# The order of work in the slots of a windowed attention, and of its last output units

## The chip, the cores and the metric

One Trainium2 chip, 8 cores, each with its own share of the tokens and no exchange between them. The metric is the time of the slowest core in microseconds, as the median of several runs. One further execution was recorded by the profiler; its rows are quoted below.

## The reference

The input x is (2, 4096, 2048). It is normalized, and the result xn goes through an attention and a feed-forward network side by side:

```python
xn = _layernorm(x, axis=-1)
x = x + attn(xn) + ffn(xn)            # attn returns xn + out
# attn: h = rmsnorm(xn); Q, K, V = h @ W.T + h @ A.T @ B.T / 16, 16 heads of 128; RoPE on Q and K
valid = (j <= i) & (j >= i - 512 + 1)
attn = softmax(Q @ K.T / sqrt(128) + mask)
out = (attn @ V) @ wo.T + low rank
# ffn: up and gate of fwht(xn * SU) / 64, silu(gate) * up, fwht over 8192, down to 2048
```

## The kernel before

Each core has 1024 tokens of one sequence and the 512 before them. It keeps the activations transposed in SBUF in bf16; the weights stream through four slots of `war` (1 MB each), loaded by GpSimd's queue in the order of `LOADS`, each when `consumed` says that its slot is free.

After a first stage (normalization, the 32 projection units of head group 0, the first step of the transform for the feed-forward part) come 128 **slots**. Slot S serves one attention item, a head `hh` of a group `hg` of four heads and a tile `qt` of 128 queries against 640 keys, and one **unit** that fills TensorE while the softmax runs: in slots 0 to 95 `project(32 + S)` for the next head group (16 matmuls of 512 columns and a low-rank one; per group 20 units of Q and K, which are rotated, then 12 of V), in slots 96 to 127 an output unit k = S - 96 (12 matmuls, over heads 0 to 11, for output columns `og` and token tile `tt`).

The item's steps, by engine:

- TensorE `scores` (L694, L696) into one of two banks `psc`, `turn_probs` (five transposes, L706) into one of two banks `ptv`, `mix`, the product with V (L714), into the same bank
- VectorE `soft_first` (mask and maximum, L1038), `soft_second` (reciprocal L1044, multiplication L1046)
- ScalarE `exponent` (L1341), `turned` (copy of the transposes, L1348), `mixed` (copy of the product, L1355)

A unit lands in one of two banks `pj`. V is copied by ScalarE (L1332). Q and K are multiplied with cosines by VectorE (`rope_first`, L1001), copied crosswise by ScalarE (L1318, L1319), multiplied with sines and added by VectorE (`rope_second`, L1006, L1009). An output unit is added to an accumulator by VectorE (`add_first`, L1137); the accumulators are x scaled by GpSimd (L601) before.

Each engine works through its own list strictly in the order written, and semaphores join them. TensorE's slot is turning (S-1), scores (S), unit, product (S-1). The waits: scores(S) for exponent(S-2), turning(I) for the multiplication of I and for `mixed(I-2)`, product(I) for `turned(I)`; at the first item of a head group scores wait for the last V copy (`a_v`). `mixed(0)` waits for `d_x1s`, the end of the stores of the transform to `x1scr`, as it overwrites their source.

After the slots come two low-rank units (L782) over all heads, and 32 **last units** (four matmuls over heads 12 to 15, L794, and a low-rank one, L796), added by VectorE (L1151), stored to `base` by SP's queue (L529), in order of `og`, within it `tt`. Among its adds VectorE makes four block sums (L1145) of the reloaded transform, which SP's queue loads (L525) once the last product with V is done (`t_av` 128). The base stores stand behind that load in the queue. The feed-forward stage follows: `u_open` and its companions in 33 rounds (L801), then the down projection (L912).

Of the kernel before, what the change touches and what calls it, by code (L numbers as in the profile page):

```python
# [9 lines left out]
AF = mybir.ActivationFunctionType  # L10
# [4 lines left out]
NF = 16  # L15
# [104 lines left out]
def build_nc():  # L120
# [21 lines left out]
    with es:  # L142
# [217 lines left out]
        def consumed(w):  # L360
# [11 lines left out]
            if kind == "ob":  # L372
                return t_o2, 16 * a + 16
# [55 lines left out]


# [63 lines left out]
        def prog_sync(sy):  # L494
# [116 lines left out]
        def prog_tensor(t):  # L611
# [135 lines left out]

            for S in range(128):
                if S >= 1:
                    turn_probs(S - 1)  # L750
                scores(S)
                if S < 96:
                    project(32 + S)
                else:
                    k = S - 96
                    og, tt = divmod(k, 8)
                    if tt == 0:
                        wait_load(("oa", og, 0))
                        wait_load(("oa", og, 1))
                    if k == 0:  # L760
                        t.wait_ge(a_v, 47)
                    elif k == 1:
                        t.wait_ge(a_v, 48)
                    else:
                        t.wait_ge(v_o1, k - 1)
                    if og == 0:
                        t.wait_ge(a_ao, 64 + 4 * tt + 4)
                    for d in range(12):
                        mm = t.matmul(pj[k % 2], ao_at(d, tt * 128, 128),  # L769
                                      wslot(("oa", og, d // 8))[:, (d % 8) * 512:(d % 8 + 1) * 512],  # L770
                                      start=(d == 0), stop=(d == 11))
                    mm.then_inc(t_o1, 1)
                if S >= 1:
                    mix(S - 1)
            turn_probs(127)
            mix(127)

            t.wait_ge(a_ao, 128)
            for s in range(2):
                t.wait_ge(v_o1, 31 + s)  # L780
                for d in range(NF):
                    mm = t.matmul(pj[s], loraA(d), ao_at(d, s * 512, 512), start=(d == 0), stop=(d == 15))  # L782
                mm.then_inc(t_so, 1)
            for k in range(32):
                og, tt = divmod(k, 8)
                w = ("ob", og // 2, 0)
                if k % 16 == 0:
                    wait_load(w)
                if k < 2:
                    t.wait_ge(a_so, 2)  # L790
                else:
                    t.wait_ge(v_o2, k - 1)
                for d in range(4):
                    t.matmul(pj[k % 2], ao_at(12 + d, tt * 128, 128),  # L794
                             wslot(w)[:, ((og % 2) * 4 + d) * 512:((og % 2) * 4 + d + 1) * 512], start=(d == 0), stop=False)
                t.matmul(pj[k % 2], s1o[:, tt * 128:(tt + 1) * 128], lb[:, og * 512:(og + 1) * 512],  # L796
                         start=False, stop=True).then_inc(t_o2, 1)
# [10 lines left out]
            def u_open(n):  # L808
# [3 lines left out]
                else:  # L812
                    t.wait_ge(a_exp, 128)
# [750 lines left out]
```

## Time and profile before

| | us |
|---|---|
| median of 3 runs (lowest 2168.01, highest 2453.78) | 2168.28 |
| span of the profiled execution, core 0, the slowest | 2166.8 |
| spans of the other seven cores | 2157.3 to 2166.4 |
| TensorE busy (10146 matmuls) | 2015.4, 93% |
| VectorE busy | 1085.3, 50% |
| ScalarE busy | 724.4, 33% |
| GpSimd busy | 96.6, 4% |
| matmuls on the chain that ended last | 84% |

The span goes from the first to the last instruction of a core; the runs' time also holds what lies around it. Busy is the sum of an engine's instructions. TensorE's matmuls overlap in its pipeline and their ends are modelled, so neighbours that follow each other look busy throughout, and the distance between two starts tells more. "Idle before" is the time in which the engine did nothing ahead of the row, with what ended it. PEld is the load of a stationary operand, which runs ahead of its matmul.

### The profile page before, as it was taken

To read this page: it belongs to the slowest core of one execution; us is meant where nothing else is said; L and a number is where in the kernel's file an instruction comes from. 1 tells how busy PE (TensorE), PEld (TensorE's weight loads), DVE (VectorE), ACT (ScalarE), POOL (GpSimd) and SP (SyncE) were. 2 spreads that over 40 slices of the span, in tenths; PEclk is the share of its full clock that TensorE was granted. 3 is DMA by queue.
4 is the path that set the end of the run, shared out by engine and by line. 5 is a ranking of instruction groups with operands and counts; after the bars stand their busy time and mean duration, and the time that the engine had idled before them with its cause. 6 is when DMAs were issued, how large, how long until landed. Compare 5 with 4: busy or idle time off the path is not lost.

```text
span 2166.8 us, 30817 instructions; the slowest of 8 cores (2157.3 to 2166.8 us)
## 1 busy us (share of the span) xinstructions
PE 2015.4 (93%) x10146; PEld 956.8 (44%) x10344; DVE 1085.3 (50%) x1984; ACT 724.4 (33%) x1283; POOL 96.6 (4%) x162
## 2 busy tenths in 40 slices
PE   4779799999998999899999999999999499999998
PEld 2333355455454443344444444444444144444443
DVE  6544664563663554545557656655765694010101
ACT  4453365565564441233333333333333000000000
POOL 2000000000001100000000000000000000000000
PEclk9979899999999999999999999999999799999999
DMA  9433421321514446945548545745545846656561
GB/s 248 84 78 78 94 43 21 59 40 21 79 30 119 96 69 163 188 78 88 88 78 166 88 79 97 156 79 87 90 78 87 244 78 114 119 106 127 97 135 41
DMA packets 48809, 211.80 MB, mean 98 GB/s; under 512 B 7504, under 2 KB 7888, under 8 KB 29072
## 3 DMA queue, kind: packets, MB, share of 16 engines
q0 software_dynamic: 20864, 134.75, 39.6%
q1 hardware_dynamic: 27792, 75.07, 11.4%
q8 instruction: 89, 1.46, 0.3%
q14 instruction: 64, 0.52, 0.1%
HBM read 315.18 MB, written 29.36 MB: 159 GB/s over the span
## 4 chain that ended last, share of the span: by engine, by line
PE 84%; DVE 6%; issue 4%; DMA 3%; ACT 2%; SPq 0%; DVEq 0%; ACTq 0%
PE sc L801 28%; PE pj L678 11%; PE sc L912 10%; PE tv L801 7%; PE pj L670 7%; PE tv L912 5%; PE pj L912 5%; PE tv L706 2%; PE tv L714 1%; PE pj L874 1%; ACT tmp L1341 1%; DMA xq<-xs 1%; DVE sc L1038 1%; DMA yq<-zscr 1%; PE pj L794 1%
## 5 line engine op out<-in xcount | busy, mean ns | idle before, releaser
L678 PE MATMUL pj<-hreg,war 128*128 128x512 bf16 x1273 | 298.3, 388 | 0.5 <-issue 0.2
L678 PEld LDWEIGHTS pj<-hreg,war 128*128 128x128 bf16 x1280 | 125.3, 100 | 150.4 <-issue 13.0
L801 PE MATMUL sc<-yq,war 128*128 128x512 bf16 x752 | 175.0, 379 | 0.8
L670 PE MATMUL pj<-war,hreg 128*128 128x512 bf16 x764 | 173.0, 379 | 0.4 <-issue 0.3
L1262 DVE TENSOR_TENSOR ao<-sc,mx 128x512 f32<-128x512 f32 x16 | 11.0, 688 | 321.2 <-PE sc L912 321.2
L1038 DVE CUSTOM_DVE_ANT_0 sc<-sc,mx 128x640 f32<-128x640 f32 x128 | 106.6, 832 | 114.4 <-PE sc L696 114.4
L912 PE MATMUL sc<-war,hreg 128*128 128x512 bf16 x351 | 129.0, 382 | 0.6
L1185 DVE SCALAR_TENSOR_TENSOR tmp<-sc,wu_s,ao 128x512 bf16<-128x512 f32 x96 | 71.9, 749 | 108.1 <-ACT ao L1428 62.4
L801 PE MATMUL sc<-yq,mx 128*128 128x512 bf16 x501 | 120.0, 379 | 0.6
L801 PEld LDWEIGHTS sc<-yq,war 128*128 128x128 bf16 x768 | 75.1, 98 | 90.6
L1341 ACT ACTIVATE tmp<-sc,smax_s 128x640 bf16<-128x640 f32 x128 | 101.7, 794 | 32.9 <-DVE smax_s L1038 28.2
L1428 ACT ACTIVATE ao<-sc,wu_s 128x512 f32<-128x512 f32 x96 | 65.4, 681 | 140.3 <-PE sc L801 140.3
L670 PEld LDWEIGHTS pj<-war,hreg 128*128 128x128 bf16 x768 | 73.3, 98 | 86.8 <-issue 1.7
L912 PE MATMUL sc<-war,yq 128*128 128x512 bf16 x249 | 85.0, 381 | 26.8 <-DVE hreg L1204 26.7
L1434 ACT COPY ao<-sc 128x512 f32<-128x512 f32 x96 | 56.3, 586 | 154.4 <-PE sc L801 154.4
L1348 ACT COPY tmp<-tv 128x640 bf16<-128x640 bf16 x128 | 88.6, 692 | 46.3 <-PE tv L706 43.5
L769 PE MATMUL pj<-war,ao 128*128 128x512 bf16 x372 | 89.6, 387 | 0.6
L1006 DVE TENSOR_TENSOR tmp<-tmp,rop 128x512 bf16<-128x512 bf16 x80 | 55.2, 690 | 61.4 <-ACT tmp L1319 61.4
L706 PE MATMUL tv<-identb_s,tmp 128*128 128x128 bf16 x640 | 57.1, 220 | 26.1 <-DVE tmp L1046 21.6
L1355 ACT CAST ao<-tv 128x128 bf16<-128x128 f32 x96 | 25.5, 266 | 158.2 <-PE tv L714 148.2
L801 PEld LDWEIGHTS sc<-yq,mx 128*128 128x128 bf16 x512 | 50.1, 98 | 60.4
L912 PE MATMUL sc<-war,xq 128*128 128x512 bf16 x219 | 68.8, 381 | 0.4
(243 smaller groups left out, 3331.2 us busy)
## 6 DMA issues: line engine op xcount, KB each, us to landing
war<-wupT POOLq DMA_DIRECT2D x32, 1024.0 KB, 9.9
war<-wgT POOLq DMA_DIRECT2D x32, 1024.0 KB, 9.7
war<-wdT POOLq DMA_DIRECT2D x32, 1024.0 KB, 10.3
hreg<-xs SPq DMA_DIRECT2D x8, 1024.0 KB, 9.0
war<-wqT POOLq DMA_DIRECT2D x8, 1024.0 KB, 10.6
war<-wkT POOLq DMA_DIRECT2D x8, 1024.0 KB, 16.2
war<-wvT POOLq DMA_DIRECT2D x8, 1024.0 KB, 9.5
out<-ao SPq DMA_DIRECT2D x32, 256.0 KB, 3.7
```

The costliest lines, as they stand in the source:

```text
L670: t.matmul(bank, h_at(seg, d, (i % 4) * 128, 128), wslot(("v", hg, d // 8))[:, (d % 8) * 512:(d % 8 + 1) * 512], start=(d == 0), stop=False)
L678: t.matmul(bank, wslot(w)[:, d * 256 + (i % 2) * 128: d * 256 + (i % 2) * 128 + 128], h_at(seg, d), start=(d == 0), stop=False)
L706: mm = t.transpose(ptv[I % 2].bitcast(BF16)[:, k * 128:(k + 1) * 128], ebuf[I % 2][:, k * 128:(k + 1) * 128], identb_s)
L769: mm = t.matmul(pj[k % 2], ao_at(d, tt * 128, 128), wslot(("oa", og, d // 8))[:, (d % 8) * 512:(d % 8 + 1) * 512], start=(d == 0), stop=(d ...
L801: mm = t.matmul(bank, left[:, d * 128:(d + 1) * 128], right[:, d * 512:(d + 1) * 512], start=(first and d == 0), stop=(d == 7), skip_group ...
L912: mm = t.matmul(dbank[tt], zplace[ztile[16 * q + tile]][:, tt * 128:(tt + 1) * 128], wslot(w)[:, ((j % 2) * 4 + q) * 512:((j % 2) * 4 + q ...
L1038: v.tensor_tensor_reduce(psc[I % 2][:, 0:640], psc[I % 2][:, 0:640], mx[:, mc:mc + 640], -1.0, BIG, ALU.add, ALU.min, smax_s[:, (I % 2) * ...
L1185: v.scalar_tensor_tensor(u_at(n, oh, th * 512, 512), bank, wu_s[:, 2 * n + oh: 2 * n + oh + 1], part, op0=ALU.mult, op1=ALU.add).then_inc( ...
L1341: s.activation(ebuf[I % 2], psc[I % 2][:, 0:640], AF.Exp, bias=smax_s[:, p:p + 1], scale=-1.0, accum_out=smax_s[:, p + 1:p + 2]).then_inc( ...
L1348: s.copy(atbuf[I % 2], ptv[I % 2].bitcast(BF16)[:, 0:640]).then_inc(a_at, 1)
L1428: s.activation(out, bu["A"], AF.Identity, scale=wu_s[:, 2 * n + oh: 2 * n + oh + 1]).then_inc(a_su, 1)
L1434: s.copy(out, bg["A"]).then_inc(a_sg, 1)
```

## The change

In TensorE's slot the order becomes scores (S), unit, turning (S-1), product with V (S-2). VectorE and ScalarE follow: VectorE takes the unit of the slot before at the head of its slot (`rope_first` or `add_first`), then the reduction; ScalarE copies the transposes of S-2, then the product of S-3. The wait for the last V copy of a head group moves from `scores` to `mix`. After slot 127 the low-rank unit is made by halves of the tokens, in the banks `psc`, and the last units are taken by halves of the tokens: first tiles 0 to 3 for all four `og`, then tiles 4 to 7. The first half begins before products 126 and 127 are done. The base stores follow the new order, and the weight slots of the last units come free after 24 and 32 of them instead of 16 and 32. The computation is the same.

```diff
@@ def consumed(w):
-                return t_o2, 16 * a + 16
+                return t_o2, 24 + 8 * a
@@
+        def o2_of(k):
+            half, r = divmod(k, 16)
+            og, j = divmod(r, 4)
+            return half, og, 4 * half + j
@@ prog_sync
-            for og in range(4):
-                for tt in range(8):
-                    sy.wait_ge(v_o2, 8 * og + tt + 1)
-                    sy.dma_start(out=base_d[tt * 128:(tt + 1) * 128, og * 512:(og + 1) * 512],
-                                 in_=acc_at(tt, og)).then_inc(d_bs, 16)
+            for k in range(32):
+                half, og, tt = o2_of(k)
+                sy.wait_ge(v_o2, k + 1)
+                sy.dma_start(out=base_d[tt * 128:(tt + 1) * 128, og * 512:(og + 1) * 512],
+                             in_=acc_at(tt, og)).then_inc(d_bs, 16)
@@ scores(I)
-                    t.wait_ge(a_v, 12 * (hg + 1))
@@ mix(I)
                 t.wait_ge(a_at, I + 1)
+                if I % 32 == 0:
+                    t.wait_ge(a_v, 12 * (hg + 1))
@@ prog_tensor: out_first(k) is the old output unit; new are
+            def out_rank(half):
+                if half == 0:
+                    t.wait_ge(a_exp, 127)
+                    t.wait_ge(a_ao, 112)
+                else:
+                    t.wait_ge(a_exp, 128)
+                    t.wait_ge(a_ao, 128)
+                for d in range(NF):
+                    mm = t.matmul(psc[half][:, 0:512], loraA(d), ao_at(d, half * 512, 512), start=(d == 0), stop=(d == 15))
+                mm.then_inc(t_so, 1)
+
+            def out_last(k):
+                half, og, tt = o2_of(k)
+                w = ("ob", og // 2, 0)
+                if half == 0 and tt == 0 and og % 2 == 0:
+                    wait_load(w)
+                t.wait_ge(v_o1, 32) if k < 2 else t.wait_ge(v_o2, k - 1)
+                for d in range(4):
+                    t.matmul(pj[k % 2], ao_at(12 + d, tt * 128, 128),
+                             wslot(w)[:, ((og % 2) * 4 + d) * 512:((og % 2) * 4 + d + 1) * 512], start=(d == 0), stop=False)
+                if k % 16 == 0:
+                    t.wait_ge(a_so, half + 1)
+                t.matmul(pj[k % 2], s1o[:, tt * 128:(tt + 1) * 128], lb[:, og * 512:(og + 1) * 512],
+                         start=False, stop=True).then_inc(t_o2, 1)
@@ the loop over slots
             for S in range(128):
-                if S >= 1:
-                    turn_probs(S - 1)
                 scores(S)
                 if S < 96:
                     project(32 + S)
                 else:
...
+                    out_first(S - 96)
                 if S >= 1:
-                    mix(S - 1)
+                    turn_probs(S - 1)
+                if S >= 2:
+                    mix(S - 2)
+            out_rank(0)
             turn_probs(127)
+            mix(126)
+            for k in range(4):
+                out_last(k)
             mix(127)
+            for k in range(4, 16):
+                out_last(k)
+            out_rank(1)
+            for k in range(16, 32):
+                out_last(k)
@@ u_open(0)
                     t.wait_ge(a_exp, 128)
+                    t.wait_ge(a_so, 2)
@@ prog_vector
             for S in range(128):
-                U = 32 + S
+                U = 31 + S
+                if 32 <= U < 128 and is_rope(U):
+                    rope_first(U)
+                if S >= 97:
+                    add_first(S - 97)
                 soft_first(S)
-                if U <= 128 and is_rope(U - 1):
-                    rope_second(U - 1)
+                if U < 128 and is_rope(U):
+                    rope_second(U)
                 soft_second(S)
...
+            add_first(31)
@@ prog_scalar
-            for S in range(130):
+            def low_rank_out(k):
+                s.wait_ge(t_so, k + 1)
+                s.activation(s1o[:, k * 512:(k + 1) * 512], psc[k][:, 0:512], AF.Identity, scale=rowmask[3]).then_inc(a_so, 1)
+
+            for S in range(128):
                 if S >= 2:
-                    mixed(S - 2)
-                if 1 <= S <= 128:
-                    turned(S - 1)
+                    turned(S - 2)
+                if S >= 3:
+                    mixed(S - 3)
                 if S <= 96:
                     after_unit(31 + S)
-                if S < 128:
-                    exponent(S)
...
+                exponent(S)
+            turned(126)
+            mixed(125)
+            turned(127)
+            low_rank_out(0)
+            mixed(126)
+            mixed(127)
+            low_rank_out(1)
```

## Rows read from the trace of the kernel before

**Rows 1.** Table of windows, core 0: busy us (instructions) per engine, TensorE clock, DMA share, GB/s
```profile
264.00:345.00 81.00, 79.60 (x491) 41.03 (x497) 53.52 (x120) 51.86 (x104) 1.90 (x4) 1.00 0.32 48
712.00:828.00 116.00, 106.42 (x707) 57.00 (x720) 60.82 (x149) 55.30 (x120) 7.93 (x9) 1.00 0.35 63
828.00:882.00 54.00, 45.81 (x205) 18.03 (x207) 29.04 (x41) 2.60 (x5) 1.58 (x3) 0.97 0.99 230
882.00:1683.00 801.00, 795.43 (x3630) 362.09 (x3703) 472.99 (x737) 292.68 (x475) 33.85 (x64) 1.00 0.59 100
```

**Rows 2.** Timeline of 228 to 262 us: start, us, engine, line, operation; idle before and releaser
```profile
238.57 0.69 PE L706 MATMUL tv<-identb_s,tmp 128*128 128x128 bf16 x5 [3.90 <-DVE tmp L1046]
...
252.20 0.27 ACT L1355 CAST ao<-tv 128x128 bf16<-128x128 f32 x1 [10.05 <-DMA x1scr<-yq]
...
256.47 0.69 PE L706 MATMUL tv<-identb_s,tmp 128*128 128x128 bf16 x5 [2.83 <-DVE tmp L1046]
```

**Rows 3.** Timeline of the weight loads of TensorE, 262 to 300 us
```profile
263.85 3.17 PEld L678 LDWEIGHTS pj<-hreg,war 128*128 128x128 bf16 x16
...
268.54 3.17 PEld L678 LDWEIGHTS pj<-hreg,war 128*128 128x128 bf16 x16
```

**Rows 4.** Timeline of 385 to 412 us, across the change of head group
```profile
388.04 0.48 PEld L714 LDWEIGHTS tv<-tmp,xq 128*128 128x128 bf16 x5
...
392.54 0.48 PEld L714 LDWEIGHTS tv<-tmp,xq 128*128 128x128 bf16 x5
...
395.37 0.22 PE L696 MATMUL sc<-yq 128*128 128x128 bf16 x1 [1.90 <-ACT yq L1332]
...
405.64 0.58 ACT L1318 CAST tmp<-pj 64x512 bf16<-64x512 f32 x1
...
406.92 0.69 DVE L1006 TENSOR_TENSOR tmp<-tmp,rop 128x512 bf16<-128x512 bf16 x1 [0.76 <-ACT tmp L1319]
...
408.83 0.69 DVE L1001 TENSOR_TENSOR xq<-pj,rop 128x512 bf16<-128x512 f32 x1
```

**Rows 5.** Timeline of 688 to 722 us, where the output units begin
```profile
689.84 0.22 PE L696 MATMUL sc<-xq 128*128 128x128 bf16 x1
...
695.37 10.16 POOL L601 TENSOR_SCALAR hreg<-hreg,onep_s,nmr_s 128x2048 f32<-128x2048 f32 x5
...
698.91 6.80 DVE L1046 TENSOR_SCALAR tmp<-tmp,smax_s 128x640 bf16<-128x640 bf16 x1
...
705.97 0.69 PE L706 MATMUL tv<-identb_s,tmp 128*128 128x128 bf16 x5 [6.53 <-DVE tmp L1046]
...
706.99 5.19 PE L769 MATMUL pj<-war,ao 128*128 128x512 bf16 x12
...
712.01 0.44 PE L714 MATMUL tv<-tmp,yq 128*128 128x128 bf16 x5
...
715.43 0.44 PE L714 MATMUL tv<-tmp,yq 128*128 128x128 bf16 x5
```

**Rows 6.** Timeline of 750 to 762 us, slots with output units
```profile
754.82 0.44 PE L706 MATMUL tv<-identb_s,tmp 128*128 128x128 bf16 x5 [0.29 <-DVE tmp L1046]
...
755.75 0.83 DVE L1038 CUSTOM_DVE_ANT_0 sc<-sc,mx 128x640 f32<-128x640 f32 x1 [0.59 <-PE sc L696]
...
758.35 0.68 DVE L1137 TENSOR_TENSOR hreg<-hreg,pj 128x512 f32<-128x512 f32 x1
...
758.69 0.44 PE L706 MATMUL tv<-identb_s,tmp 128*128 128x128 bf16 x5 [0.29 <-DVE tmp L1046]
```

**Rows 7.** Timeline of TensorE, 828 to 884 us: tail and first feed-forward matmul
```profile
828.83 0.44 PE L706 MATMUL tv<-identb_s,tmp 128*128 128x128 bf16 x5 [0.29 <-DVE tmp L1046]
...
840.99 1.02 PE L794 MATMUL pj<-war,xq 128*128 128x512 bf16 x4 [0.93 <-ACT rop L1422]
...
882.16 1.89 PE L801 MATMUL sc<-yq,war 128*128 128x512 bf16 x8
```

**Rows 8.** DMAs issued from 830.5 to 831.5 us: size, us from issue to landing
```profile
yq<-x1scr SPq DMA_DIRECT2D x1, 4096.0 KB, 26.2
```

More of the change, by code:

```diff
@@ L746, in prog_tensor, with out_first @@
                         first_transform(1, 4 * (u - 24) + k)
+            def out_first(k):
+                og, tt = divmod(k, 8)
+                if tt == 0:
+                    wait_load(("oa", og, 0))
+                    wait_load(("oa", og, 1))
+                if k < 2:
+                    t.wait_ge(a_v, 47 + k)
+                else:
+                    t.wait_ge(v_o1, k - 1)
+                if og == 0:
+                    t.wait_ge(a_ao, 64 + 4 * tt + 4)
+                for d in range(12):
+                    mm = t.matmul(pj[k % 2], ao_at(d, tt * 128, 128),
+                                  wslot(("oa", og, d // 8))[:, (d % 8) * 512:(d % 8 + 1) * 512],
+                                  start=(d == 0), stop=(d == 11))
+                mm.then_inc(t_o1, 1)
+            def out_rank(half):
+                if half == 0:
+                    t.wait_ge(a_exp, 127)
+                    t.wait_ge(a_ao, 112)
+                else:
+                    t.wait_ge(a_exp, 128)
[16 more added lines that the diff above has]
+                         start=False, stop=True).then_inc(t_o2, 1)
             for S in range(128):
-                if S >= 1:
-                    turn_probs(S - 1)
                 scores(S)
@@ L768, in prog_tensor @@
[L768 to L772, printed above, removed]
+                    out_first(S - 96)
                 if S >= 1:
-                    mix(S - 1)
+                    turn_probs(S - 1)
+                if S >= 2:
+                    mix(S - 2)
@@ L775, in prog_tensor @@
+            out_rank(0)
             turn_probs(127)
+            mix(126)
+            for k in range(4):
+                out_last(k)
             mix(127)
[L778 to L797, printed above, removed]
+            for k in range(4, 16):
+                out_last(k)
@@ L1147, in prog_vector @@
             for k in range(32):
-                og, tt = divmod(k, 8)
+                half, og, tt = o2_of(k)
                 v.wait_ge(t_o2, k + 1)
@@ L1408, in prog_scalar @@
                         first_transform(1, 4 * (u - 25) + k)
-            for S in range(130):
+            def low_rank_out(k):
+                s.wait_ge(t_so, k + 1)
+                s.activation(s1o[:, k * 512:(k + 1) * 512], psc[k][:, 0:512], AF.Identity, scale=rowmask[3]).then_inc(a_so, 1)
+            for S in range(128):
                 if S >= 2:
-                    mixed(S - 2)
-                if 1 <= S <= 128:
-                    turned(S - 1)
+                    turned(S - 2)
+                if S >= 3:
+                    mixed(S - 3)
                 if S <= 96:
                     after_unit(31 + S)
-                if S < 128:
-                    exponent(S)
-            for k in range(2):
-                s.wait_ge(t_so, k + 1)
-                s.activation(s1o[:, k * 512:(k + 1) * 512], pj[k], AF.Identity, scale=rowmask[3]).then_inc(a_so, 1)
+                exponent(S)
[6 more added lines that the diff above has]
+            low_rank_out(1)
             def snapshot_u(n, k, oh, bank_step, out):
```

33 lines of the change are left out of this document (8 added, 25 removed).

## Prediction

> **What bounds the kernel now.** I read the table of windows first. In the three stages that hold most of the time TensorE is busy nearly without a break: 79.60 of 81 us in the slots that project, 795.43 of 801 us in the feed-forward stage, both at a granted clock of 1.00. In the slots that carry output units it is 106.42 of 116 us, in the tail 45.81 of 54 us, there with the DMA engines at 0.99 [rows 1]. So only TensorE's own time counts, and what can be won lies where it waits. A busy share hides short waits, because matmul ends are modelled; the distance between the same step of two neighbouring slots does not, so I read slot lengths from the timeline. A slot with a projection of Q or K takes 4.69 us [rows 3], one with a projection of V 4.50 us [rows 4], though both have the same matmuls: 4.50 is the floor. A slot with an output unit takes 3.87 us, of which 0.29 us stands before the transposes as a wait for VectorE's multiplication L1046 [rows 6]. Where that multiplication came early, the same slot took 715.43 - 712.01 = 3.42 us [rows 5]: its floor.
>
> The cause is the order scores(S), unit, product with V of S-1, turning of S. Between scores and turning stands one unit, while the softmax chain must fit in it. From the start of the reduction (755.75) to the transposes (758.69) it needs 2.94 us, and the scores and their latency come before it [rows 6]. After the change turning(S) stands one unit and one whole slot later.
>
> **Part A, the start.** Before, turning(0) waits 3.90 us, because VectorE is in its transform steps [rows 2]. Then ScalarE's first copy of a product waits 10.05 us for the DMA to x1scr and goes on at 252.20 [rows 2]. That copy holds up all behind it in its queue (rotation, exponentials, turned copies), and TensorE, which had got as far as the unit of slot 2, waits, and waits again 2.83 us until 256.47 [rows 2]. The unit of slot 4 starts at 263.85 [rows 3]. The landing is not moved by the change: the transform ahead of it is neither shorter nor earlier. What changes is how far TensorE gets until then. The copy mixed(0) is now in ScalarE's slot 3 behind turned(1), so slots 0 to 3 run through their units, and the next turning (of item 2) needs mixed(0). At 252.20 ScalarE does the copy (0.27), then the two rotation copies (1.28 with their handshake [rows 4]); the unit of slot 4 starts at about 253.8. Gain 263.85 - 253.8 = 10.1 us. I add up that TensorE ends the unit of slot 3 at about 248.9 and idles for 3.6 us. After the 3.90 us and the 6.53 us idle stretches it ran at the lower level, 1.2 GHz (12 matmuls in 5.19 us [rows 5]); one such spell costs what 705.97 to 712.01 took over its work at the higher level, 6.04 - 3.14 = 2.9 us [rows 5]. 3.6 is nearer to 3.90 than to nothing, so I count one spell: A = 7.2 us; ends 10.1 (none) and 4.3 (one more at slot 1, where turning(0) and then the rotation keep TensorE waiting for 0.9 and 1.3 us).
>
> **Part B, slots 4 to 95.** Before: 689.84 - 263.85 = 425.99 us from unit to unit over 91 slots [rows 3, 5]. This holds the 0.19 us of 55 or so Q and K slots, single slots that are longer, and twice the wait for the last V evacuation, 1.90 us [rows 4]; that wait moves to the product with V two slots on, where nothing of it is left. After: 91 x 4.50 = 409.5. Gain 16.5 us. Two things must hold. VectorE's loop: multiplication with cosines 0.69, rotation on ScalarE 406.92 - 405.64 = 1.28, and from there to the next such multiplication 408.83 - 406.92 = 1.91 [rows 4], with handshake 4.0 us, below 4.50. ScalarE: 51.86 us busy in 81 us, 3.0 per slot [rows 1], nothing added. Price if VectorE's loop were the bound instead and slots stayed at 4.69: 55 x 0.19 and the odd long slots, 12.8 us less.
>
> **Parts C and D, slots 96 to 127.** After the last projection (ends 693.57, which is 3.73 after 689.84) GpSimd starts five accumulator scalings, 10.16 us in one run, at 695.37; VectorE's multiplication issued at 698.91 takes 6.80 us instead of 0.39, and TensorE stands 6.53 us [rows 5]. The change does not touch GpSimd. Item 96's multiplication is again issued after 695.37 (scores at 694.4, reduction, exponential: 697.1), so turning(96) again comes at 705.97. But by then TensorE has done scores(97) and output unit 1, a slot more than before, and the idle stretch is 5.6 us. I count again one spell at 1.2 GHz, 2.9 us. From there 30 slots remain to the end of output unit 31, at 3.42: 102.6. New: 12.4 + 102.6 + 2.9 = 117.9 us from the end of the last projection. Before: to 828.10, which is 828.83 less the product (0.28) and the wait (0.45) ahead of it [rows 7]: 134.5 us. Gain 16.6 us. VectorE now has the accumulation ahead of the reduction: from one reduction (755.75) to the end of the accumulation (758.35 + 0.68) it needs 3.28 us [rows 6], 0.14 less than the floor; if this margin goes, a slot costs perhaps 3.5, and 2 us are lost in all.
>
> On the lock between GpSimd and VectorE, the Trainium skill, SBUF — State Buffer, section "SBUF: two separate sides", says that the two engines' shared port pair is an exclusive lock, held for a whole instruction, and that the other blocks. By that rule a wait would end with the GpSimd instruction under way; the trace agrees on the blocking and not on its length, since 6.80 us span more than one of five.
>
> **Part E, the tail.** Before, 828.83 to 840.99 takes 12.16 us [rows 7] for turning, product and two low-rank units (2 x 16 x 0.216 = 6.9): 4.7 us are waits and one slow spell. Then 32 last units with VectorE's four block sums: 882.16 - 840.99 = 41.17 us [rows 7]. After: 41.17 for the same units (pace and block sums are VectorE's and stay), 6.9 for the ranks, five small steps of 0.28, and the two waits for ScalarE's low-rank copy. Each was 0.93 with nothing between [rows 7]; now four matmuls (0.86) go ahead of the wait, but the first copy queues behind the copy turned(127), so I take 0.6 and 0.3 (ends 0 and 0.93 each): 50.4. Before, from 828.10: 54.1. Gain 3.7 us.
>
> SP's queue: the 4 MB load of x1scr waits for product 127, which is now behind the first low-rank unit and four last units, 10 us later in the stage, where before it was 2.7; the 32 base stores wait behind it as now. It took 26.2 us beside two weight loads [rows 8], and the engines are at 0.99 [rows 1]; as the weight loads now run alone for the first 8 us, I let it land 30 us after output unit 31. VectorE needs it at k = 20, 33.6 us after: cost nothing; if it again took 26.2, 3 us. The ob slot is free at 24 units instead of 16; the weights for round 1 are then issued 12 us ahead of the next stage, with a round of 24.6 us (801 us for 32.5 rounds [rows 1]) between: cost nothing.
>
> **The sum.** 7.2 + 16.5 + 16.6 + 3.7 = 44.0 us. The profiled execution's span is 2166.8 us, the median 2168.28: 1.5 us lie around the span, and I take the gain from the median: 2124.
>
> **The rivals.** (1) The clock stays up at the start, or falls where the DMA wait swallows it: 2.9 less, and if it stays up in slot 97 too, 2118. For it: idle stretches shorter than 3.90 and 6.53. Against: in the tail, where no wait was long, its mean is 0.97 [rows 1], so it fell there too. Chance 0.26. (2) VectorE's loop bounds Q and K slots: 2124 + 12.8 = 2137; against it 4.0 under 4.50, for it the same handshakes in series. With smaller losses of that kind (block sums held by the load, odd slots), 2129 to 2140: 0.17. (3) VectorE gets in between two scalings of GpSimd: item 96's multiplication ends by 699.2, no stall and no spell, 5.6 + 2.9 less: 2115. The 6.80 us speak against it: 0.05. It is what the rule of the Trainium skill, SBUF — State Buffer, section "SBUF: two separate sides", would give. (4) Slower: the x1scr load, issued 7 us later into full DMA engines, is served last. The load, 8 MB of base stores and four weight loads of 1 MB make 16 MB, 70 us at 230 GB/s [rows 1]; counted from its issue at 10 us, it lands last at 80. VectorE's block sums and its adds behind them, and with these TensorE's banks, wait from 33.6 to 80: 46 us, the time is 2170. It turns slower from a landing 78 us after unit 31, 68 us after its issue against the 26.2 of now. Chance 0.02; over 2% slower (2212) would need the double, 0.01.
>
> **How the numbers follow.** Forecast 2124 (2120 to 2128): 0.50. Faster by over 2%, which is also about what a measurement of this kernel tells from no change, begins at 2124.9: half of the forecast's case and most of the two faster rivals, 0.52; within 2%: 0.47; slower by over 2%: 0.01. The range takes in both faster rivals but the last us or so, and most of rival 2: 2114 to 2139.
>
> **What would show it.** Slot distances of 4.50 throughout slots 4 to 95, and 3.42 in the output slots, right; 4.69 would mean rival 2. No wait of TensorE for a V evacuation at slots 32, 64 and 96. One multiplication of some 8 us around GpSimd's run, with TensorE idle for 5 to 6 us. The tail from unit 31 to the first feed-forward matmul 50 us. I am wrong if the landing of the x1scr store moves, if the feed-forward stage changes its length, or if VectorE waits at the first block sum.

## The result and the profile after

The changed kernel takes **2121.6 us** (median of 4 runs, lowest 2121.22, highest 2360.8) against 2168.36 for the kernel before in the same session: ratio 0.9783, 95% interval 0.9767 to 0.9799. It is 46.8 us faster. The forecast was 2124.0, and the time lies in its range of 2114 to 2139. The high values of either kernel are executions with a lower clock on some cores, and no comparison uses them.

The page after, first the span and then the shares of the chain that ended last. The chain was 84% TensorE before and is 90% now:

```profile
span 2119.0 us, 31019 instructions; the slowest of 8 cores (2111.7 to 2119.0 us)
...
PE 90%; DVE 4%; DMA 3%; issue 2%; ACT 1%; SPq 0%; DVEq 0%; ACTq 0%
```

The line numbers after: scores L698 and L700, turning L710, product L720, V units L675, Q and K units L683, output unit L766, low-rank unit L779, last unit L789 and L793, feed-forward L820; on VectorE reduction L1058, multiplication L1066, accumulation L1147, last add L1173, block sum L1167; on ScalarE turned copy L1370, product copy L1377, rotation copies L1340 and L1341, low-rank copy L1434; the scaling on GpSimd L606.

I cut both timelines at the same instructions, on the slowest core of each (core 0 before, core 5 after). The ends come from the starts of TensorE's rows.

| stretch, us | before | after | gain | forecast |
|---|---|---|---|---|
| A: start of the span to the unit of slot 4 | 263.8 | 253.7 | 10.1 | 7.2 |
| B: unit of slot 4 to unit of slot 95 | 426.0 | 409.4 | 16.6 | 16.5 |
| C, D: to the end of output unit 31 | 138.1 | 121.5 | 16.6 | 16.6 |
| E: to the first feed-forward matmul | 54.1 | 50.1 | 4.0 | 3.7 |
| feed-forward stage | 802.1 | 802.1 | 0.0 | 0 |
| wait ahead of the down projection | 31.2 | 32.1 | -0.9 | 0 |
| the rest | 451.6 | 450.2 | 1.4 | 0 |
| span | 2166.8 | 2119.0 | 47.8 | 44.0 |

B is 409.4 us on all eight cores (425.9 to 426.2 before), E 50.1 on all (52.4 to 54.1), C and D 120.2 to 121.5 (137.7 to 139.0 before). Only A is far from its forecast.

**The table of windows after** (busy us and instructions of each engine, TensorE clock, DMA share, GB/s) answers [rows 1]. TensorE is busy in 409.69 of 410 us of the projecting slots and in all 103 us of the output slots, where [rows 1] had 106.42 of 116:

```profile
253.00:663.00 410.00, 409.69 (x2644) 216.22 (x2642) 229.60 (x539) 246.04 (x516) 7.93 (x15) 1.00 0.26 51
...
681.00:784.00 103.00, 103.00 (x706) 55.97 (x704) 61.98 (x150) 52.18 (x121) 9.37 (x9) 0.98 0.40 82
...
835.00:1637.00 802.00, 800.34 (x3709) 362.50 (x3706) 472.52 (x736) 293.36 (x476) 33.84 (x64) 1.00 0.51 100
```

**The slots.** Weight loads of TensorE in a slot with a Q or K unit, which answer [rows 3]: the unit starts every 4.50 us, where it was 4.69:

```profile
303.20 3.17 PEld L683 LDWEIGHTS pj<-hreg,war 128*128 128x128 bf16 x16
...
307.70 3.17 PEld L683 LDWEIGHTS pj<-hreg,war 128*128 128x128 bf16 x16
```

Who waits has turned round. In the table of waits (us in total, times, longest) the line of ScalarE's turned copy waiting for the transposes stood at 43.5 us in 89 waits before. It is now:

```profile
ACT tmp L1370 <- PE tv L710: 177.1, 120, 3.1
```

TensorE no longer waits for ScalarE or VectorE in a regular slot; they wait for it. That is what a bounding engine looks like from its neighbours.

**The start**, timeline of 235 to 258 us, which answers [rows 2]:

```profile
239.19 0.44 PE L710 MATMUL tv<-identb_s,tmp 128*128 128x128 bf16 x5 [1.14 <-DVE tmp L1066]
...
241.10 5.30 PE L683 MATMUL pj<-hreg,war 128*128 128x512 bf16 x16 [1.20 <-ACT tmp L1341]
...
252.06 0.27 ACT L1377 CAST ao<-tv 128x128 bf16<-128x128 f32 x1 [4.37 <-DMA x1scr<-yq]
252.47 0.44 PE L710 MATMUL tv<-identb_s,tmp 128*128 128x128 bf16 x5 [1.35 <-ACT ao L1377]
...
253.77 3.61 PE L683 MATMUL pj<-hreg,war 128*128 128x512 bf16 x16 [0.31 <-ACT tmp L1341]
```

The copy that waits for the store starts at 252.06 (252.20 before), as forecast, and the unit of slot 4 starts at 253.77 (forecast 253.8). On the other cores the store landed between 247.2 and 251.7, and on three of them (0, 4 and 6) TensorE no longer waited for it. The unit of slot 2 took 5.30 us where others take 3.62: TensorE's clock was down in it, ahead of the DMA wait and not behind it. Windows of the same core show the clock (the next to last two columns are clock and DMA share, before GB/s):

```profile
238.00:241.50 3.50, 1.16 (x10) 0.63 (x10) 2.49 (x6) 1.96 (x5) 0.00 (x0) 1.00 0.96 208
241.50:245.00 3.50, 3.50 (x10) 1.26 (x9) 2.60 (x8) 2.26 (x6) 0.00 (x0) 0.51 1.04 211
245.00:252.00 7.00, 6.12 (x37) 2.91 (x35) 2.98 (x7) 1.33 (x3) 0.34 (x1) 1.00 0.85 279
```

Before, the same stretch had two such spells, one on each side of the DMA wait. The windows of the kernel before, not shown above:

```profile
238.00:244.00 6.00, 5.43 (x18) 2.44 (x19) 3.38 (x8) 2.74 (x5) 0.00 (x0) 0.50 1.00 223
256.00:262.00 6.00, 5.53 (x20) 2.46 (x21) 3.28 (x8) 2.74 (x5) 0.00 (x0) 0.55 0.00 0
```

**GpSimd's run**, timeline of 668 to 700 us, which answers [rows 5]. The multiplication is held for 8.63 us, TensorE idles for 5.39 us and does the next unit at the lower level (4.95 us for 12 matmuls, granted clock 0.53 from 679.7 to 685.6; turning to turning 685.59 - 679.25 = 6.34, 2.92 more than 3.42). Then the slots are 699.27 - 695.85 = 3.42 us apart. The sixth scaling stands alone; a multiplication issued under it, at 684.98, takes 1.61 us and so ends with it:

```profile
668.66 10.15 POOL L606 TENSOR_SCALAR hreg<-hreg,onep_s,nmr_s 128x2048 f32<-128x2048 f32 x5
...
670.36 8.63 DVE L1066 TENSOR_SCALAR tmp<-tmp,smax_s 128x640 bf16<-128x640 bf16 x1
...
679.25 0.69 PE L710 MATMUL tv<-identb_s,tmp 128*128 128x128 bf16 x5 [5.39 <-DVE tmp L1066]
...
680.81 4.95 PE L766 MATMUL pj<-war,ao 128*128 128x512 bf16 x12
...
684.36 2.06 POOL L606 TENSOR_SCALAR hreg<-hreg,onep_s,nmr_s 128x2048 f32<-128x2048 f32 x1 [5.55 <-DMA hreg<-xs]
...
684.98 1.61 DVE L1066 TENSOR_SCALAR tmp<-tmp,smax_s 128x640 bf16<-128x640 bf16 x1
...
685.59 0.44 PE L710 MATMUL tv<-identb_s,tmp 128*128 128x128 bf16 x5
...
695.85 0.44 PE L710 MATMUL tv<-identb_s,tmp 128*128 128x128 bf16 x5
...
699.27 0.44 PE L710 MATMUL tv<-identb_s,tmp 128*128 128x128 bf16 x5
```

**The tail**, timeline of TensorE, 784 to 835 us, and the load of x1scr (size, us from issue to landing), which answer [rows 7] and [rows 8]:

```profile
784.77 0.44 PE L710 MATMUL tv<-identb_s,tmp 128*128 128x128 bf16 x5
...
790.80 0.38 PE L793 MATMUL pj<-lor,rop 128*128 128x512 bf16 x1 [0.43 <-ACT rop L1434]
...
812.57 0.38 PE L793 MATMUL pj<-lor,rop 128*128 128x512 bf16 x1
...
821.33 1.02 PE L789 MATMUL pj<-war,xq 128*128 128x512 bf16 x4 [1.63 <-DVE hreg L1173]
...
834.88 3.62 PE L820 MATMUL sc<-yq,war 128*128 128x512 bf16 x16
```
```profile
yq<-x1scr SPq DMA_DIRECT2D x1, 4096.0 KB, 18.8
```

By the distance between starts the two waits for the low-rank copy cost 0.60 us (its row shows 0.43 of idle time) and 0.23 (812.57 is 1.09 behind its first four matmuls, where others are 0.86). Three waits of 1.63 us behind VectorE's block sums remain.

### The profile page after: what moved, and what is told of

Read it like the earlier page. It is cut to its first block, busy times and chain, and to the rows that moved or that the text cites. A ratio compares the mean times of both kernels' runs of the same rounds, so it can differ in the third digit from the quotient of the medians.

```text
span 2119.0 us, 31019 instructions; the slowest of 8 cores (2111.7 to 2119.0 us)
## 1 busy us (share of the span) xinstructions
PE 2006.9 (95%) x10344; PEld 953.8 (45%) x10344; DVE 1086.6 (51%) x1984; ACT 711.4 (34%) x1283; POOL 96.4 (5%) x162
## 4 chain that ended last, share of the span: by engine, by line
PE 90%; DVE 4%; DMA 3%; issue 2%; ACT 1%; SPq 0%; DVEq 0%; ACTq 0%
PE sc L820 28%; PE pj L683 12%; PE sc L932 11%; PE tv L820 8%; PE pj L675 7%; PE tv L932 5%; PE pj L932 5%; PE pj L766 4%; PE tv L710 2%; PE tv L720 2%; PE sc L698 1%; PE pj L894 1%; DMA yq<-zscr 1%; PE pj L789 1%; DMA x1scr<-yq 1%
## 5 line engine op out<-in xcount | busy, mean ns | idle before, releaser
L683 PE MATMUL pj<-hreg,war 128*128 128x512 bf16 x1280 | 296.7, 386 | 1.5 <-ACT tmp L1341 1.5
L683 PEld LDWEIGHTS pj<-hreg,war 128*128 128x128 bf16 x1280 | 124.4, 99 | 150.4 <-issue 11.8
L820 PE MATMUL sc<-yq,war 128*128 128x512 bf16 x768 | 176.2, 379 | 0.0
L675 PE MATMUL pj<-war,hreg 128*128 128x512 bf16 x768 | 173.6, 379 | 0.1
L1370 ACT COPY tmp<-tv 128x640 bf16<-128x640 bf16 x128 | 88.5, 692 | 184.6 <-PE tv L710 177.1
L1058 DVE CUSTOM_DVE_ANT_0 sc<-sc,mx 128x640 f32<-128x640 f32 x128 | 106.4, 831 | 79.3 <-PE sc L700 75.9
L820 PE MATMUL sc<-yq,mx 128*128 128x512 bf16 x512 | 121.0, 379 | 0.0
L820 PEld LDWEIGHTS sc<-yq,war 128*128 128x128 bf16 x768 | 75.2, 98 | 90.6
L675 PEld LDWEIGHTS pj<-war,hreg 128*128 128x128 bf16 x768 | 73.2, 98 | 86.8 <-issue 1.5
L1456 ACT ACTIVATE ao<-sc,wu_s 128x512 f32<-128x512 f32 x96 | 65.4, 681 | 121.5 <-PE sc L820 121.5
L766 PE MATMUL pj<-war,ao 128*128 128x512 bf16 x384 | 90.3, 386 | 0.0
L820 PEld LDWEIGHTS sc<-yq,mx 128*128 128x128 bf16 x512 | 50.1, 98 | 60.4
L1229 DVE TENSOR_TENSOR hreg<-hreg 128x1024 bf16<-128x1024 bf16 x98 | 65.8, 686 | 3.9 <-DVE hreg L1226 0.5
L1478 ACT CAST hreg<-pj 128x512 bf16<-128x512 f32 x96 | 51.6, 589 | 45.5 <-PE pj L894 45.4
```

The lines of the kernel that those rows point to most:

```text
L675: t.matmul(bank, h_at(seg, d, (i % 4) * 128, 128), wslot(("v", hg, d // 8))[:, (d % 8) * 512:(d % 8 + 1) * 512], start=(d == 0), stop=False)
L683: t.matmul(bank, wslot(w)[:, d * 256 + (i % 2) * 128: d * 256 + (i % 2) * 128 + 128], h_at(seg, d), start=(d == 0), stop=False)
L766: mm = t.matmul(pj[k % 2], ao_at(d, tt * 128, 128), wslot(("oa", og, d // 8))[:, (d % 8) * 512:(d % 8 + 1) * 512], start=(d == 0), stop=(d ...
L820: mm = t.matmul(bank, left[:, d * 128:(d + 1) * 128], right[:, d * 512:(d + 1) * 512], start=(first and d == 0), stop=(d == 7), skip_group ...
L1058: v.tensor_tensor_reduce(psc[I % 2][:, 0:640], psc[I % 2][:, 0:640], mx[:, mc:mc + 640], -1.0, BIG, ALU.add, ALU.min, smax_s[:, (I % 2) * ...
L1229: v.tensor_add(zplace[pa], zplace[pa], zplace[pb]).then_inc(v_bt, 1)
```

## The experiments

All take the changed kernel as their base unless said otherwise. The kernel before ran beside each: 2168.42 us with the first four, 2169.13 with the next four, 2170.05 with the last two. Ratios are against it. "The stretches" are those of the table above, and where a time differs by less than the intervals can tell, the verdict is taken from the stretch on all eight cores.

**1. The new slots with the old tail.** This asks whether the two halves of the change add.

```diff
@@ the end of TensorE's list
-            out_rank(0)
             turn_probs(127)
             mix(126)
-            for k in range(4):
-                out_last(k)
             mix(127)
...
+            t.wait_ge(a_ao, 128)
...
```

What is left out is the old tail as it was: two low-rank units over 512 tokens in `pj`, then 32 last units by `og` and within it `tt`, with the low-rank copies of ScalarE, the order of the base stores and the release of the weight slots that belong to them.

> The changed slots with the old tail (both low-rank units after product 127, last units by og). My theory: slots and tail are separate terms; slots and start stay as in the changed kernel, and from the end of output unit 31 to the first feed-forward matmul it takes 0.56 + 0.56 for the turnings and products 125 to 127, about 2 us of waits for the last copies, 6.9 for the low-rank units, 1.4 for a spell at 1.2 GHz, 0.93 for the low-rank copy and 41.2 for the last units, 53.5 instead of 50.1 us: 2125.0 us. Rival: the gain of the tail came only from the products left over by the new slot order; then the tail stays at 50 to 51 us and the time at 2122.

Measured 2124.61 us (2123.7 to 2124.77), ratio 0.9796 (0.9781 to 0.9812). The other stretches are as in the changed kernel; the tail is 53.2 us on seven cores and 54.9 on core 7, where the clock fell at 787.2. TensorE on core 5 shows what the new tail hides:

```profile
786.12 0.44 PE L709 MATMUL tv<-identb_s,tmp 128*128 128x128 bf16 x5 [0.87 <-ACT xq L1389]
...
787.54 0.44 PE L719 MATMUL tv<-tmp,yq 128*128 128x128 bf16 x5 [0.70 <-ACT tmp L1382]
788.59 2.75 PE L813 MATMUL pj<-ao,loraA_s 128*128 128x512 bf16 x12 [0.61 <-ACT xq L1389]
...
796.59 1.02 PE L825 MATMUL pj<-war,xq 128*128 128x512 bf16 x4 [0.93 <-ACT rop L1446]
```

The new tail is worth 53.2 - 50.1 = 3.1 us behind the new slots. Nearly all of it is waits for ScalarE: measured from start to start, these four places cost 1.03 + 0.86 + 0.77 + 1.10 = 3.76 us, and the two that are left in the new tail 0.60 + 0.23 = 0.83. The spell at 1.2 GHz that I had expected came on core 7 alone. The other 0.9 of E's 4.0 on core 0 is the balance of two things. Five of the eight cores before, core 0 among them, had a clock spell there, at 830 to 832, and 54.0 to 54.1 us; the three without it had 52.4. The new slots with the old tail had 53.2 without a spell, since they leave it one turning and one product more (0.56 us).

**2. The wait for the last V copy back ahead of the scores.**

```diff
@@ scores(I)
                 if I % 32 == 0:
                     t.wait_ge(v_rope, 40 * (hg + 1))
+                    t.wait_ge(a_v, 12 * (hg + 1))
@@ mix(I)
                 t.wait_ge(a_at, I + 1)
-                if I % 32 == 0:
-                    t.wait_ge(a_v, 12 * (hg + 1))
```

> The changed kernel with the wait for the last V copy of a head group put back ahead of the scores of its first item. My theory: the wait costs 1.9 us at slots 32 and 64, where TensorE's own work is the bound; at slot 0 it is swallowed by the wait for the x1scr store, and at slot 96 by GpSimd's run of scalings: 2121.6 + 3.8 = 2125.4 us. Rival 1: it costs at all four places, 2128.3. Rival 2: the slot of slack that the softmax now has absorbs it, 2121.6.

Measured 2125.51 us (2123.91 to 2126.93), ratio 0.9801 (0.9785 to 0.9816). B is 412.9 us on cores 0, 3, 5 and 6, 3.5 more than 409.4. It is the two waits at slots 32 and 64, here on core 3, each 1.73 us from start to start:

```profile
378.73 0.38 PE L699 MATMUL sc<-yq 128*128 128x512 bf16 x1 [1.57 <-ACT yq L1353]
...
524.43 0.38 PE L699 MATMUL sc<-xq 128*128 128x512 bf16 x1 [1.57 <-ACT xq L1353]
```

At slot 96 the wait costs some 2 us in that slot and gives it back in the next two, since GpSimd's run holds the item anyway. On cores 1, 2, 4 and 7 B is 413.6 to 415.1, because there the clock behaved as I had forecast it for the changed kernel. On all eight cores it stayed up at 238 to 241. On these four, whose store landed late, TensorE then waited 2.75 to 4.04 us for it, and the clock fell behind that wait; on the other four it waited 1.42 to 1.86 us, and the clock stayed up. Windows and timeline of core 2:

```profile
238.00:245.00 7.00, 5.81 (x38) 2.84 (x37) 5.36 (x13) 4.30 (x8) 0.00 (x0) 1.00 1.00 205
251.50:258.30 6.80, 5.09 (x21) 2.65 (x22) 3.04 (x8) 4.36 (x10) 0.00 (x0) 0.50 0.87 137
```
```profile
230.94 0.38 PE L699 MATMUL sc<-xq 128*128 128x512 bf16 x1 [1.04 <-ACT xq L1353]
...
240.84 3.61 PE L683 MATMUL pj<-hreg,war 128*128 128x512 bf16 x16 [1.19 <-ACT tmp L1340]
...
253.21 0.69 PE L711 MATMUL tv<-identb_s,tmp 128*128 128x128 bf16 x5 [4.04 <-ACT ao L1376]
...
254.76 5.39 PE L683 MATMUL pj<-hreg,war 128*128 128x512 bf16 x16
```

The unit of slot 4, at 254.76, took 5.39 us: 1.8 us on the path. In the changed kernel the same lengthening (5.30 in slot 2) falls ahead of the DMA wait, which it only shortens, to 1.35 us. The wait for V in slot 0 (1.04 us at 230.94) takes the place of the wait for turning(0) (1.14 us at 239.19 in the changed kernel), so that only one wait, not two close together, stands ahead of the unit of slot 2. That the time came within 0.1 us of the expected 2125.4 is partly luck: on core 2, the slowest, B is 5.2 us longer than in the changed kernel, where I had expected 3.8, and C and D together are 1.5 us shorter (120.0), where I had expected no change.

**3. The product right behind its own turning**, one slot nearer than in the change.

```diff
@@ the loop over slots
                 if S >= 1:
                     turn_probs(S - 1)
-                if S >= 2:
-                    mix(S - 2)
+                    mix(S - 1)
             out_rank(0)
             turn_probs(127)
-            mix(126)
```

> The changed kernel with the product with V of item S-1 right behind its turning, not one slot further back. My theory: the distance between turning and product must hold ScalarE's copy, from the start of the turning 0.6 to the copy, 0.7 for it and 0.1 after, 1.4 us against 0.28 of transposes: each slot is 1.1 us longer, 126 x 1.1 = 139 us, 2261 us, slots of 5.6 and 4.5 us. Rival: only the distance from scores to turning mattered, and the time stays at 2122. If the short idle stretches also bring TensorE to 1.2 GHz, the slots are longer still, up to 8 us and over 2400 us.

Measured 2267.12 us (2266.29 to 2532.96), ratio 1.0454 (1.0437 to 1.047): slower. TensorE and ScalarE of core 7, slots with a Q or K unit:

```profile
303.93 3.62 PE L683 MATMUL pj<-hreg,war 128*128 128x512 bf16 x16
...
307.60 0.44 PE L710 MATMUL tv<-identb_s,tmp 128*128 128x128 bf16 x5
309.03 0.44 PE L720 MATMUL tv<-tmp,xq 128*128 128x128 bf16 x5 [0.98 <-ACT tmp L1368]
...
309.58 2.75 PE L683 MATMUL pj<-hreg,war 128*128 128x512 bf16 x12
```
```profile
308.19 0.69 ACT L1368 COPY tmp<-tv 128x640 bf16<-128x640 bf16 x1 [1.95 <-PE tv L710]
```

From turning (307.60) to product (309.03) it is 1.43 us, where 0.28 is back to back, and a slot is 309.58 - 303.93 = 5.65 us. Over 91 slots that is 514.6 us against 409.4. Turning behind the unit without the product one item further back is 99 us slower than the kernel before and 146 slower than the whole change. The distance of the product is as much a part of the gain as that of turning.

**4. GpSimd's scalings spaced**, one per slot, each behind a multiplication of VectorE.

```diff
@@ GpSimd's list
                 gp.wait_ge(d_acc[tt], 16)
+                if tt >= 1:
+                    gp.wait_ge(v_nrm, 96 + tt)
```

> The changed kernel with GpSimd's eight accumulator scalings spaced, each from the second on waiting for the multiplication of item 95 + tt. My theory: the 5.4 us in which TensorE waits for the multiplication of item 96, and the spell at 1.2 GHz behind it, come from GpSimd's five scalings in one run; spaced, one scaling falls beside the reduction of each slot and ends before the next multiplication. From the unit of slot 95 to the end of output unit 31 it takes 4.50 + 31 x 3.42 + 2.6 = 113.1 us instead of 121.5: 2113.2 us. Rival: VectorE and GpSimd cannot work beside each other at all, each scaling lengthens a slot by 2.03 less the 0.14 us of margin, 8 x 1.9 = 15 us in slots 97 to 104: with the 8.4 us won, 2128.

Measured 2113.15 us (2112.04 to 2457.31), ratio 0.9742 (0.9721 to 0.9763). The stretch C, D is 113.0 us on all cores (121.5), without a clock spell. Timeline of 668 to 676 us:

```profile
668.09 2.05 POOL L608 TENSOR_SCALAR hreg<-hreg,onep_s,nmr_s 128x2048 f32<-128x2048 f32 x1
...
669.80 0.52 DVE L1068 TENSOR_SCALAR tmp<-tmp,smax_s 128x640 bf16<-128x640 bf16 x1
...
670.56 2.04 POOL L608 TENSOR_SCALAR hreg<-hreg,onep_s,nmr_s 128x2048 f32<-128x2048 f32 x1 [0.42 <-DVE tmp L1068]
...
670.92 0.83 DVE L1060 CUSTOM_DVE_ANT_0 sc<-sc,mx 128x640 f32<-128x640 f32 x1
```

The reduction (670.92, 0.83 us) runs beside a scaling at its usual length. The multiplication issued 0.34 us before a scaling's end takes 0.52 instead of 0.39. So of VectorE's steps here only the multiplication is kept out, and only until the scaling under way ends, if no other is queued right behind it.

**5 and 6. The store wait split.** `mixed(0)` overwrites only what the first two of four stores to x1scr read. With a semaphore of their own for these two, ScalarE's copy no longer waits for the others. Experiment 5 does it in the kernel before, 6 in the changed one.

```diff
-                    sy.dma_start(out=x1scr_d[:, c:c + 4096], in_=fw_home(th, kh)).then_inc(d_x1s, 16)
+                    sy.dma_start(out=x1scr_d[:, c:c + 4096], in_=fw_home(th, kh)).then_inc(d_x1h if th == 0 else d_x1s, 16)
@@ mixed(I)
                 if I == 0:
-                    s.wait_ge(d_x1s, 64)
+                    s.wait_ge(d_x1h, 32)
...
```

The other waits for these stores count to 32 on `d_x1s`, or on both.

> The kernel before, with its own semaphore for the two stores of the transform's first half, so that the first copy of a product no longer waits for the second half's stores, whose source it does not overwrite. My theory of part A: the landing of the second half's store holds the start of the slots; without that wait the unit of slot 4 starts at about 256 instead of 263.9 us: 2160 us. Rival: VectorE's late softmax is what holds the start, and the wait for the store stands beside it: 2167 to 2168.

> The same edit in the changed kernel. My theory: here the wait for the store holds TensorE for only 1.35 + 0.31 us, since the new order lets it run one unit further before it needs the first copy; the gain is 1.7 us, 2120 us, and with the expectation for the kernel before, part A of the change is worth some 4.5 us without this wait, not 10.9. Rival: the store's wait costs as much as before the change, 8 us: 2114.

Measured 2161.62 us (ratio 0.9966, 0.9952 to 0.998) and 2120.4 us (0.9773, 0.9755 to 0.979). From the first scores to the unit of slot 4, on the eight cores:

| | all stores waited for | only the first two |
|---|---|---|
| kernel before | 30.7 to 33.6 us | 25.1 to 25.2 |
| changed kernel | 21.8 to 24.2 | 21.8 |

In experiment 6 (core 0) the copy of product 0 runs at once, with no wait ahead of it:

```profile
247.85 0.27 ACT L1378 CAST ao<-tv 128x128 bf16<-128x128 f32 x1
```

So the change gains 3.4 us there without the DMA wait (25.2 - 21.8) and 9.5 with it, on the cores compared: some 6 of the 10 us of A are that wait, passed later in the slots. In the changed kernel the store landed at 247.2 to 252.0, and the core where it landed at 247.4 was at its 21.8 already. The 1.2 us between experiment 6 and the change lie within the intervals; the stretch is what shows it.

**7. The block sums spread**: eight half sums, one each after k = 17, 19, ..., 31, in place of four pairs.

```diff
-                if k == 20:
+                if k == 17:
                     v.wait_ge(d_x1l, 16)
-                    block_sum(xt1, b12, b11, True, 0)
...
+                if k in sums:
+                    half_sum(*sums[k])
```

> The changed kernel with VectorE's four block sums in eight halves of 1.2 us, one after each second add from k = 17 on, instead of pairs at k = 20, 23, 26, 29. My theory: the three waits of TensorE of 1.63 us (and what is around them, 4.9 us in all) come from pairs of sums between two adds; VectorE has 15 x 0.65 + 9.4 = 19 us of work for units that take TensorE 16.9 us, so some 2 us stay: the tail takes 47 instead of 50.1 us, 2118.5 us. Rival: VectorE's sum of work is the bound in either arrangement and nothing moves, or it now waits for the load of x1scr at k = 17, which landed 18.8 us after its issue: 2121 to 2124.

Measured 2117.7 us (2117.35 to 2118.5), ratio 0.9766 (0.9749 to 0.9784). The tail is 46.6 us on all cores (50.1). A pair of sums (2.35 us) held two adds back and TensorE's bank with them, 1.63 us each time; a single one costs 0.41 to 0.49.

**8. The spaced scalings, the split wait and the spread sums together.**

> The changed kernel with the spaced scalings, the split semaphore and the spread block sums together. My theory: the three gains lie in separate stretches of TensorE's time and add up, 8.4 + 1.7 + 3.1 = 13.2 us: 2108.4 us. Rival: what one wins another wait takes back, above all at the load of x1scr and the base stores in the tail, where the DMA engines are full: 2112 or more.

Measured 2109.39 us (2109.08 to 2355.96), ratio 0.9726 (0.9709 to 0.9744). The feed-forward stage was 802.0 on five cores, but 803.1 on core 4, 804.5 on core 7 and 804.7 on core 0, the slowest. ScalarE's timeline there and TensorE's wait:

```profile
863.40 1.07 ACT L1480 CAST hreg<-pj 128x512 bf16<-128x512 f32 x2 [6.44 <-DMA base<-xq]
```
```profile
PE pj L897 <- ACT hreg L1480: 2.3, 1, 2.3
```

ScalarE's first copy into the accumulators waits for all 32 base stores, which are now due earlier.

**9. The same with one semaphore of the base stores per token tile**, so that the copy waits only for the tiles that it overwrites.

```diff
-                             in_=acc_at(tt, og)).then_inc(d_bs, 16)
+                             in_=acc_at(tt, og)).then_inc(d_bs[tt], 16)
@@ ScalarE's copy
-                    if n == 0:
-                        s.wait_ge(d_bs, 512)
+                    if th == 0 and first_place[t] < 32 and t < 32:
+                        s.wait_ge(d_bs[first_place[t] // 4], 64)
```

> The kernel with all three edits, and beside it one semaphore per token tile for the base stores, so that ScalarE's first copies of feed-forward results wait only for the stores of the tile that they overwrite. My theory: in the kernel with the three edits ScalarE stands 6.4 us for the last base store on three cores, and TensorE 2.3 us behind it; with the last units by token halves the stores of tile 0 land in the first half of the tail, so this wait goes: 2109.4 - 2.7 = 2106.7 us, feed-forward stage 802.0 us on all cores. Rival: the DMA engines, full in the tail, hold another wait of the same size (the weights of the next rounds): 2109.

Measured 2107.42 us (2106.61 to 2309.02, 7 runs), ratio 0.9713 (0.9698 to 0.9729); the feed-forward stage is 802.0 us on all cores. It is the fastest version, 62.6 us below the kernel before, where the change is 46.8 below it. The intervals of 8 and 9 overlap, so that the last 2 us are real is told by the stage's length alone.

**10. The spaced scalings in the kernel before.**

> The kernel before, with GpSimd's scalings spaced as in the changed one. My theory: GpSimd's run costs the kernel before 6.5 us of waiting and 2.9 for the slow spell; spaced, slots 97 to 127 take 3.87 us each, from the unit of slot 95 to the end of output unit 31 6.5 + 31 x 3.87 + 2.6 = 129.1 instead of 138.0 us: 2159.5 us. Then the change wins 129.1 - 113.0 = 16.1 us in this stretch without GpSimd's run, against 16.5 with it: the part that I called C is worth nothing of its own. Rival: GpSimd and VectorE collide in each slot, as the softmax chain is now on TensorE's path, 8 x 1 to 2 us: 2167 or more.

Measured 2160.45 us (2158.54 to 2418.6), ratio 0.9952 (0.9936 to 0.9969). C, D is 129.4 us (138.1), its slots 3.87. Without GpSimd's run the change gains 129.4 - 113.0 = 16.4 us there, and with it 138.1 - 121.5 = 16.6, so on the cores compared the run costs both kernels the same. By the medians of eight cores it costs the kernel before 8.7 us and the changed one 7.5, as the spell behind it is shorter on most cores of the latter.

## Why the prediction was right, and where it was wrong

**The step that failed is the clock term in part A.** The prediction put it as "3.6 is nearer to 3.90 than to nothing, so I count one spell: A = 7.2 us". Measured is A = 10.1, which is the start of slot 4's unit at 253.77 with no spell behind it. The clock did fall, once. But it fell at 241.5, in the unit of slot 2, and the DMA wait took up the delay: TensorE ended its work of slot 3 at about 251.1 (252.47 - 1.35) and not at 248.9, and still waited. That is rival 1 in its second form, "falls where the DMA wait swallows it", with the chance 0.26, and the time measured is its 2124 - 2.9 = 2121. The forecast of 2124 was near because the wrong term, 2.9 us, is small beside the whole gain, and not because every step held. My error was to give the spell to the longest wait and to set the two short ones ahead of it aside. Those waits of 1.14 and 1.20 us, with a few small matmuls between them, which I had named and used only for an end of the range, are what stood ahead of the spell on all eight cores. Experiment 2 speaks for it: one of the two is gone, the clock stays up there on all eight cores, and it falls behind the DMA wait on the four where that is long. It is no proof that the pair brings the clock down: in the tail of experiment 1 waits of 0.87, 0.70 and 0.61 us stood close together on every core, and the clock fell on one. Of the 3.6 us of idle time that I counted on, 1.35 were left: the spell that came first took 1.7, and the steps of slots 0 to 3 some 0.5 more than I had summed.

**Part A's mechanism held.** Landing, order on ScalarE and the start at 253.8 came out within 0.15 us on the cores compared. That closeness is partly luck, as the store landed anywhere between 247.2 and 252.0 on the eight cores, and between 249.1 and 253.1 before. Experiments 5 and 6 show that the queue behind `mixed(0)` was most of it.

**Part B held**: 4.50 us in every slot, 16.6 against 16.5. VectorE's loop did not bound it, so rival 2 falls. The V wait is 3.5 us of it (experiment 2), against the 2 x 1.90 of [rows 4]; the row of a 512-column matmul of 0.22 us is missing ahead of that row, and on the cores that have it the wait is 1.68.

**Parts C and D held in each term**: idle 5.39 (5.6 forecast), the multiplication 8.63 us (some 8), spell 2.92 (2.9), slots 3.42. VectorE kept the 0.14 us of margin that I had seen. Rival 3, that VectorE gets in between two scalings, falls: it waited through what was left of the run of five, 8.63 us against the 2.03 of one. Experiment 4 gives the lock its other side: a scaling that stands alone holds the multiplication until its own end and no longer (0.52 us for one issued 0.34 before the end, 1.61 for one issued 1.44 before it). The Trainium skill, SBUF — State Buffer, section "SBUF: two separate sides", says that whoever comes first keeps the shared ports for its whole instruction. The traces agree for a scaling that stands alone, and not for five back to back, where the wait ends with the last of them.

**Part E**: 4.0 against 3.7. The two waits for the copies cost 0.60 and 0.23 us (0.6 and 0.3 forecast), and the last units together 0.2 us less than the 41.17 taken over from before. Of the 4.0 us, 1.7 are the spell that the kernel before had there on the core compared; on the three cores without it, E fell from 52.4 to 50.1.

**Rival 4 fell.** The x1scr load was issued 10 us after output unit 31 and landed 18.8 us later, 29 us after it (30 forecast), ahead of the block sum that needs it at 33.5.

**Outside the parts** the wait ahead of the down projection and the rest gave together 0.5 us, which no step named. The span fell by 44.0 + 2.9 (A) + 0.1 (B) + 0.3 (E) + 0.5 = 47.8 us, and the median by 1.0 less than the span.

**Not tried.** VectorE's and ScalarE's lists were reordered together with TensorE's, and what their order is worth by itself no run shows.

## What to carry to other kernels

Where an engine is busy throughout by the profile, take the distance between the same step of neighbouring slots. The shortest slot that already occurs in the trace is the floor, and in this kernel all slots came down to it once each chain between two steps of that engine spanned more of its own work than its latency, here 2.9 us from the reduction to the transposes, with the scores ahead of it, and 1.4 us for the copy of the transposes. Moving one step can squeeze the next: with turning moved and the product left near, 99 us were lost against the kernel before. A wait for a DMA in an in-order queue costs all that is queued behind it, so place it as late as its own use allows, and give it the narrowest semaphore.

## What the runs showed of the hardware

- The granted clock has two levels here, 1.00 and about 0.50 (2.4 and 1.2 GHz). It fell after the two waits of 1.14 and 1.20 us in the start of the changed kernel. In the start of experiment 2 it fell after single waits of 2.75 to 4.04 us and not after single ones of 1.42 to 1.86. At slot 96 of the same experiment all cores waited 1.84 to 2.06 us, and on one, core 4, the clock fell behind it: the unit took 4.30 us for its 12 matmuls instead of 2.75, at a clock of 0.63 from 673.5 to 677.7. Yet in experiment 3 TensorE idled about 1 us in each 5.65 us slot, busy 66.95 of 81 us, and kept 1.00, in a window of core 7:

```profile
264.00:345.00 81.00, 66.95 (x417) 34.25 (x415) 44.52 (x101) 41.63 (x87) 1.06 (x2) 1.00 0.16 30
```

- So the length of one wait does not tell whether the clock falls. In the start the DMA engines were at 0.96 and more, and here at 0.16. Full DMA engines alone do not bring the clock down: from 238 to 245 in experiment 2 they were at 1.00, and so was the clock. Whether they matter beside a wait was not tried.
- What one spell costs depends on where it falls: 1.7 us in the unit of slot 2 (5.30 against 3.62), 0.7 to 2.2 in the unit of slot 4 in experiment 2 (4.36 to 5.82), 2.9 through a whole output slot, and nothing where a longer wait follows.
- A multiplication of VectorE is kept out until the end of a back-to-back run on GpSimd (8.63 us), while its masked reduction runs beside a scaling at its usual 0.83 us.
